# Four planning words of a slot stored side by side, and register loads that read them with a stride

## The edit

The four words of a slot are now kept next to each other, in HBM and in SBUF, so one store and one load move them where three and three did. Before, every eight slots had 16 words of pairs for TensorE, then eight for ScalarE, then eight for SyncE, and each read took eight words in a row. After, TensorE's read takes two words from each of four slots (a step of four words between slots), and the reads of ScalarE and SyncE take one word from each of eight slots. The numbers of words read and of reads stay.

```diff
-        steps = pl[0:1, 5, NP_ - 4 * BPAD:NP_].bitcast(i32)
-        steps_by = steps.rearrange("p (g x) -> p g x", x=4 * BODY)
+        steps = pl[0:1, 5, NP_ - 4 * BPAD:NP_].bitcast(i32).rearrange("p (s c) -> p s c", c=4)
...
-        def steps_at(engine, at, n, top):
+        def steps_at(engine, slot, n, first, last, top):
...
-                steps[0:1, at:at + n], engines=[engine], min_val=0, max_val=top,
+                steps[0:1, slot:slot + n, first:last + 1], engines=[engine], min_val=0, max_val=top,
...
-            for at, n, cut in ((0, 2, slice(0, 2)), (2 * BPAD, 1, slice(2, 3)), (3 * BPAD, 1, slice(3, 4))):
-                sp.dma_start(plan_d[at:at + n * BPAD].rearrange("(j q c) -> q j c", q=P, c=n), plan_i[:, :, cut],
-                             allow_slow_non_contiguous=True).then_inc(st_plan, 16)
-            sp.wait_ge(st_plan, 48)
+            sp.dma_start(plan_d[:].rearrange("(j q c) -> q j c", q=P, c=4), plan_i[:, :, :], allow_slow_non_contiguous=True).then_inc(st_plan, 16)
+            sp.wait_ge(st_plan, 16)
             await_unit(sp, "t_keys", 4)
-            for at, n, to in ((0, 2, 0), (2 * BPAD, 1, 2), (3 * BPAD, 1, 3)):
-                sp.dma_start(steps_by[:, :, to * BODY:(to + n) * BODY],
-                             plan_d[at:at + n * BPAD].rearrange("(o g x) -> o g x", o=1, x=n * BODY)).then_inc(ld_row, 16)
+            sp.dma_start(steps, plan_d[:].rearrange("(o s c) -> o s c", o=1, c=4)).then_inc(ld_row, 16)
...
-                    rows = steps_at(mybir.EngineType.SP, 4 * s + 3 * BODY, BODY, A_ROWS - 1)
+                    rows = steps_at(mybir.EngineType.SP, s, BODY, 3, 3, A_ROWS - 1)
...
-                        banks = steps_at(mybir.EngineType.Activation, 4 * s + 2 * BODY, BODY, (BANKS - 1) * 512)
+                        banks = steps_at(mybir.EngineType.Activation, s, BODY, 2, 2, (BANKS - 1) * 512)
...
-                        banks = steps_at(mybir.EngineType.PE, s // BODY * 4 * BODY + s % BODY * 2, BODY, (BANKS - 1) * 512)
+                        banks = steps_at(mybir.EngineType.PE, s, BODY // 2, 0, 1, (BANKS - 1) * 512)
```

More of the change, by code:

```diff
@@ L534, in load_block @@
                 sp.dma_start(a_blk[n % ABLK][:, 0:VB_COLS[u]].rearrange("p (g r) k -> p g (r k)", r=STRIP), A_d[:, u * SPB:u * SPB + k, :]).then_inc(a_in[n % ABLK], 16)
-            sp.wait_ge(ld_row, 48)
-            sp.wait_ge(st_plan, 64)
+            sp.wait_ge(ld_row, 16)
+            sp.wait_ge(st_plan, 32)
             loaded = 0
@@ L1379, in _ @@
             act.wait_ge(q_low, CHUNKS)
-            act.wait_ge(ld_row, 48)
+            act.wait_ge(ld_row, 16)
             def top_of(n):
@@ L1711, in _ @@
             pe.matmul(ps[:, BANKS - 1, 0:KEYS], no_weights, key_row, start=True, stop=True).then_inc(counted, BANKS)
-            pe.wait_ge(ld_row, 48)
+            pe.wait_ge(ld_row, 16)
             def block_products(n, first, end):
```

## What the kernel has to compute

```python
src = edge_index[0]
dst = edge_index[1]
loop_mask = (src != dst).astype(h.dtype)[:, None]
for l in range(L):                       # L = 3
    msgs = h[src] * loop_mask
    agg = jax.ops.segment_sum(msgs, dst, num_segments=N)
    x_neigh = agg @ W_conv[l] + b_conv[l]
    h = jnp.concatenate([x_neigh, h], axis=-1) @ W_upd[l] + b_upd[l]
    h = jax.nn.relu(h)
```

## Baseline

| | before |
| --- | --- |
| median of 3 executions | 5196.55 us (5194.29 to 5196.89) |
| profiled execution, its own time | 5192.56 us |
| its span | 5190.8 us |
| TensorE matmul busy | 4720.3 us (91%) |
| VectorE busy | 3655.2 us (70%) |
| ScalarE busy | 2755.4 us (53%) |
| L1757, two in a slot | x2368, 610.1 us |
| L544 stores, one in a slot | x1184, 98.0 KB each |

### One profiled run, no edit

One profiled execution on the slowest core, in us unless ns is written; L12 is line 12 of the kernel. 1 busy time (PEld: TensorE's weight loads), 2 busy tenths in 40 slices (PEclk: granted clock), 3 DMA queues, 4 the chain that ended last, 5 costly groups with the idle time before them and its releaser, 6 DMA issues.

```text
span 5190.8 us, 104696 instructions
## 1 busy us (share of the span) xinstructions
PE 4720.3 (91%) x27719; PEld 3477.3 (67%) x27720; DVE 3655.2 (70%) x9506; ACT 2755.4 (53%) x7037; POOL 1833.4 (35%) x1948
## 2 busy tenths in 40 slices
PE   5888999999999999899999998799998899999998
PEld 3446777778888888644444444677777776777774
DVE  7997787784443333488888888766666666788886
ACT  4665555552111111488888887543333333788884
POOL 1000000000110000177777776577777775111111
PEclk9999999999999999899999999799999999999999
DMA  4456665665554555322222222244344444233330
GB/s 91 156 159 195 196 199 187 194 198 185 195 201 173 207 191 191 89 55 55 55 55 55 55 55 48 81 111 106 106 107 107 106 107 106 77 139 140 127 120 25
DMA packets 389108, 650.09 MB, mean 125 GB/s; under 512 B 91667, under 2 KB 330221, under 8 KB 363706
## 3 DMA queue, kind: packets, MB, share of 16 engines
q1 hardware_dynamic: 331370, 526.22, 30.8%
q0 software_dynamic: 57424, 120.01, 9.8%
HBM read 511.57 MB, written 134.42 MB: 124 GB/s over the span
## 4 chain that ended last, share of the span: by engine, by line
PE 46%; POOL 22%; DMA 11%; issue 10%; DVE 6%; ACT 2%; SPq 2%; DVEq 0%; ACTq 0%; POOLq 0%
PE ps L1722 17%; POOL rg L608 14%; PE ps L1980 8%; DMA A_d<-scaled 8%; PE ps L1757 5%; POOL rg L654 4%; POOL planes L654 4%; PE ps L1897 2%; DMA rg<-tab_L,tabs 2%; PE ps L1644 2%; PE ps L1626 1%; PE ps L1899 1%; DVE rg L1041 1%; DVE tabs L1305 1%; DMA planes<-tab_L,tabs 1%
## 5 line engine op out<-in xcount | busy, mean ns | idle before, releaser
L1722 PE MATMUL ps<-planes 128*128 128x384 bf16 (+1 forms) x7350 | 1341.9, 327 | 2.8 <-issue 1.4
L1722 PEld LDWEIGHTS ps<-planes 128*128 128x128 f16 (+1 forms) x7350 | 1038.5, 143 | 161.5 <-issue 8.6
L608 POOL DMA_INDIRECT rg<-tab_L,tabs x832 | 798.2, 959 | 841.2 <-DMA tab_L<-planes 588.0
L1479 ACT ACTIVATE scaled<-onehot,rg 128x128 f32<-128x128 f32 x2912 | 873.8, 387 | 178.9 <-DMA rg<-tab_L,tabs 169.8
L1842 PE MATMUL ps<-scaled,rg 128*128 128x512 f32 x1664 | 908.2, 636 | 0.0
L1423 ACT ACTIVATE scaled<-ps 128x392 f16 x1184 | 559.6, 497 | 478.5 <-PE ps L1757 301.5
L1041 DVE TENSOR_SCALAR rg<-onehot,tabs 128x392 f16<-128x392 f16 x2368 | 638.9, 321 | 177.9 <-PE ps L1757 155.0
L1841 PEld LDWEIGHTS ps<-rg,onehot 128*128 128x128 f32 x1664 | 283.9, 189 | 595.3 <-DVE planes L1141 465.8
L1757 PE MATMUL ps<-rg 128*128 128x392 f16 x2368 | 610.1, 352 | 18.9 <-DVE rg L1041 3.9
L1980 PE MATMUL ps<-tabs,planes 128*128 128x256 f32 x2450 | 587.8, 391 | 12.6 <-DVE tabs L1305 10.3
L1141 DVE TENSOR_TENSOR planes<-planes,ps 128x512 f32 x832 | 570.9, 686 | 3.5 <-issue 0.3
(11 more groups left out here) (273 smaller groups left out, 6972.0 us busy)
## 6 DMA issues: line engine op xcount, KB each, us to landing
planes<-A_d SPq DMA_DIRECT2D x196, 1568.0 KB, 8.4
A_d<-scaled SPq DMA_DIRECT2D x1184, 98.0 KB, 1.8
planes<-rows_d SPq DMA_DIRECT2D x209, 256.0 KB
rg<-tab_L,tabs POOLq DMA_INDIRECT x1248
planes<-tab_L,tabs POOLq DMA_INDIRECT x416
real_row<-real_d SPq DMA_DIRECT2D x200, 32.0 KB, 4.1
planes<-w_d SPq DMA_DIRECT2D x209, 9.0 KB
tab_L<-planes SPq DMA_DIRECT2D x7, 476.0 KB, 3.1
```

The source lines that it names most:

```text
L608: pool.indirect_dma_start(ring[:, q * GROUP + g, 0:width], None, table[:, :], bass.IndirectOffsetOnAxis(idxT[:, at:at + 1], 0)).then_inc(g ...
L1479: last = act.activation(scaled[:, s % 4, m * P:(m + 1) * P], onehot[:, q % 2, g, :], ACT.Copy, scale=ring[:, s, D + m:D + m + 1])
L1722: last = pe.matmul(ps_agg(u), a_blk[n % ABLK][:, 0:w, k], q_rows[n // VB % 2][:, k].rearrange("p t n -> p (t n)"), start=(k == 0), stop=(k ...
```

## Measured

Run time went up by 5.1%.

The changed kernel takes 5462.99 us, the kernel before 5196.72 us (medians of 8 executions each): a ratio of 1.0513, 95% interval 1.0501 to 1.0524 (the brackets behind later ratios are such intervals too), or 266 us more.

What follows compares the result with a forecast made beforehand. VectorE was taken to pace the build from 110 to 376 us, TensorE from 376 to 1180 us. 5196.55 + 50 for TensorE's reads gave about 5247 us; predicted 5245 us, 8 times in 10 between 5190 and 5360 us.

Steps and rivals of the forecast that it cites:

- what comes through of one read: Table build: 0.17 us of each of TensorE's 296 reads, some 40% of 0.44 us, was to reach the time, 50 us.
- idle time of 0.44 us: First stretch: weight load waits 0.74 us once in four slots, another wait 0.30 us; the difference was taken for a read.
- VectorE's pace: First stretch, 110 to 376 us: VectorE, busy 261.69 of 266 us, was to hide part of the longer TensorE reads.
- late copies of ScalarE: Second stretch, 376 to 1180 us: TensorE waits for these; they were to add about as much as VectorE's pace hides.
- one group of 3.52 us without idle time: Second stretch: four slots passing in 3.52 us without idle time were taken to show the read hidden by queued work.
- a read with a stride takes longer: Table build: if words must be fetched one at a time, the read was to outlast the queued work; 50 us in all.
- the transfers saved: Before the build, two stores and two loads fewer: counted as nothing; at most a fall to some 5190 us.

## Looking back

### Why the direction was right and the size was wrong

**The main cause.** TensorE reads the registers of four slots in one instruction of its own queue, and nothing behind it starts in that queue until it is done: in the changed kernel one read lasted 2.48 us from 302.4 us on, and the next register operation started at 304.9 us. The change left TensorE eight words a read, but in four runs of two words: the read takes 2.33 us instead of 0.71 us, 296 times. With only TensorE's words read that way the kernel took 5466.99 us, beside 5201.89 us of the kernel before on that chip: the whole loss. With only its words back in one row it took 5277.23 us; with its words in two runs of four, and the others' in a row, the read took 0.73 us and the kernel 5220.35 us, in one execution.

**The step that failed: what comes through of one read.** The prediction put 0.17 us of each of TensorE's 296 reads on the path, as 40% of an idle time of 0.44 us that it took for what a read in a row shows. It let VectorE's pace hide part of that in the first stretch and late copies of ScalarE add as much again in the second, so that 50 us stood. The reads had rows, under the line of their helper, and were not looked for there: 0.71 us for a read in a row, against the 0.44 us. The read got 1.62 us longer, and 266 / 296 = 0.90 us of that came through, five times the 0.17 us: 1.94 us a read in the first stretch (213.1 us over 110) and 0.29 us in the second (54.1 us over 186). The 0.71 us could have been read beforehand; the 2.33 us was in no row of the kernel before, and 40% of an idle gap was no measure of it.

**Where it comes through.** The prediction expected VectorE's pace to cover part of the first stretch, and it put the late copies' share in the second. It went the other way. In the first stretch (440 slots, no other work for TensorE) none of the added time is hidden: TensorE's reads there went from 0.65 to 2.46 us, and 110 times 1.81 us are 199 us of the 213 us lost. VectorE, busy 97% before, had left no room: TensorE's 0.65 us of read and 2.05 us of slots filled the 2.70 us of a group as nearly as VectorE's busy 2.62 us did, and the two were level. The 2.05 us were no wait for VectorE: with products of zeros put in while TensorE read, VectorE was busy only 62% of the stretch (297.33 of 478.00 us), and the slots still took 2.04 us beside the read.

In the second stretch the queued products cover most of the read. The prediction read it from one group of 3.52 us without idle time; its 186 groups took 4.20 us on average, TensorE busy for 3.84 us of them. TensorE's reads there, before:

```profile
L454 PEldq TENSOR_LOAD <-planes x186: 587/765/1887, 402.3 to 1185.6; - x186
```

and after the change:

```profile
L453 PEldq TENSOR_LOAD <-planes x186: 1979/2296/2686, 613.3 to 1452.8; - x186
```

Of 186 x 1.53 = 285 us, 54 us came through. The slower pace may also have given something back there, since the stores landed in time more often. ScalarE's waits for them in the second stretch, before:

```profile
ACT scaled L1423 <- DMA A_d<-scaled: 160.3, 53, 6.3
```

and after the change:

```profile
ACT scaled L1418 <- DMA A_d<-scaled: 74.3, 39, 3.3
```

TensorE's waits for ScalarE's copies fell there from 63.7 to 44.4 us; how much of the time this is was not measured.

**The granted clock** of the first stretch, 0.97 before and 0.61 after, is a smaller part of the same loss. With products of zeros put in while TensorE reads, the clock was 0.99 and the kernel took 5433.94 us, 29 us less than the change. The first stretch then lost 178 us instead of 213 us, and its reads of 2.28 us account for that: 110 times 1.63 us are 180 us. The other 35 us came back with the clock, part of them in the read itself, which is 2.46 us in the change. The prediction had nothing of the clock.

**What was right.** That a read with a stride takes longer and that this would reach TensorE's path; and that the transfers saved would bring nothing: TensorE's first read starts at 106.4 us with six transfers and with two. That ScalarE's late copies would add to it in the second stretch was wrong for this kernel: with TensorE's reads alone strided the whole loss is there. The trace of the changed kernel would mislead here, as it puts some of TensorE's idle time in the first stretch down to ScalarE's copies:

```profile
PE ps L1748 <- ACT scaled L1418: 68.5, 45, 1.6
```

With ScalarE's reads back in a row, and TensorE's not, nothing was won. ScalarE's and SyncE's reads matter only once TensorE's read is short: then, with these two alone strided, the kernel lost 75 us, all in the first stretch. That this is ScalarE's rather than SyncE's share rests on the trace alone (TensorE waited 72.4 us for ScalarE's copies in that stretch, ScalarE 4.2 us for SyncE's stores); the two weren't run apart.

The Trainium skill (Runtime: NRT & Kernel Launch, in "Instruction fetch mechanics") gives some 200 ns for each register loaded, even in bulk, where it speaks of loads from HBM. The words here lie in SBUF. The reads in short runs come near that figure or lie above it, with 220 ns a word on SyncE, 253 on ScalarE and 291 on TensorE in the median; those in a row do not: 528 ns for eight on SyncE are 66 ns each, so here the measurement decides.

### What to carry to other kernels

Lay out words that engines load into registers so that one load reads them in a row (here two runs of four read about as fast), in the order of its reader; a layout with fewer, tidier transfers can cost far more in its reads than it saves once at the start. Look for such loads in the trace under the line of the helper that issues them, and count their time on the issuing engine's queue as work that only what is already queued can cover. Where two engines are level in a stretch, as TensorE and VectorE were here, do not count on the pace of one to hide a longer wait on the other.

### What had not been expected of the hardware

- A read of eight words takes 0.53 to 0.71 us in one run and 0.73 us in two runs of four (TensorE), but 2.33 us in four runs of two (TensorE) and 1.76 to 2.03 us in eight single words (SyncE, ScalarE). Against the same engine's read in a row that is 3.3 times for the pairs and 3.3 and 3.1 times for the single words, so pairs seem to bring nothing over single words; no engine was tried with both. Whether it is the length of a run or their number that decides stays open; runs of four, two of them, are the only form between that was tried.
- TensorE's granted clock fell to 0.61 over a stretch in which its weight loads paused for 2.2 us once in 4.6 us, and stood at 0.99 when products of zeros filled most of that time.
